# GIN pass of a graph network: sums in one quad bank, an f32 edge layer, a split second layer

**Trace summary.** How to read it: one execution, slowest core, us unless ns; L and a number is a source line. 1 busy time by engine, 2 the same in 40 slices (tenths; PEclk the granted TensorE clock), 3 DMA queues, 4 the chain that set the end, 5 groups by cost and what they waited for, 6 DMA issues and landing times. The chain is left out here.

```text
span 3808.9 us, 89464 instructions
## 1 busy us (share of the span) xinstructions
PE 3296.5 (87%) x25134; PEld 3161.6 (83%) x25134; DVE 2833.9 (74%) x7975; ACT 2835.5 (74%) x5811; POOL 2495.6 (66%) x2663
## 2 busy tenths in 40 slices
PE   3999999999999344447999999799999979999997
PEld 2999999999998344336999999799999979999997
DVE  4888888888886777774666666466666658888887
ACT  1666666666665578875878888578888859999999
POOL 4666666666662666646777777577777757777773
PEclk7999999999999555558999999999999989999999
DMA  3555555555552799996777777577777769999996
GB/s 94 160 161 165 164 162 164 165 162 161 166 162 96 265 344 343 339 322 196 242 233 238 240 238 224 182 239 237 237 240 238 235 196 303 303 296 302 296 299 212
DMA packets 654363, 858.86 MB, mean 225 GB/s; under 512 B 136335, under 2 KB 515882, under 8 KB 654256
## 3 DMA queue, kind: packets, MB, share of 16 engines
q1 hardware_dynamic: 556954, 652.14, 52.5%
q0 software_dynamic: 94080, 205.08, 19.3%
q10 hardware_dynamic: 3222, 0.43, 0.1%
HBM read 639.00 MB, written 257.52 MB: 235 GB/s over the span
## 5 line engine op out<-in xcount | busy, mean ns | idle before, releaser
L494 POOL DMA_INDIRECT rows<-gb_scratch,node_i x490 | 502.0, 1024 | 200.3 <-issue 133.5
L494 POOL DMA_INDIRECT rows<-x_scratch,node_i x490 | 500.1, 1021 | 187.6 <-issue 131.3
L494 POOL DMA_INDIRECT rows<-x_in,node_i x490 | 512.5, 1046 | 165.0 <-issue 124.4
L494 POOL DMA_INDIRECT rows<-ga_scratch,node_i x490 | 499.2, 1019 | 176.7 <-issue 129.2
L510 DVE TENSOR_SCALAR gcn_select<-iota,place 128x256 fp32r<-128x256 f32 (+2 forms) x980 | 367.8, 375 | 217.6 <-ACT gcn_rows_hi L1482 214.6
L526 PE MATMUL gcn_agg_ps<-gcn_select,gcn_rows_hi 128*128 128x256 f32 (+2 forms) x1960 | 502.5, 290 | 17.0 <-DVE gcn_rows_lo L1453 17.0
L540 PE MATMUL gcn_h_ps<-g_hi,gcn_agg_hi 128*128 128x256 f32 x1568 | 457.0, 291 | 63.7 <-ACT gcn_h_ps L1468 62.4
L526 PE MATMUL gcn_agg_ps<-gcn_select,gcn_rows_lo 128*128 128x256 f32 (+2 forms) x1960 | 484.1, 287 | 0.0
L988 ACT ACTIVATE h1t<-h1t_ps,b_sb 128x256 f32<-128x256 f32 x392 | 164.6, 471 | 423.8 <-PE h2t_ps L591 418.3
L540 PE MATMUL gcn_h_ps<-g_lo,gcn_agg_hi 128*128 128x256 f32 x1568 | 445.8, 284 | 0.0
L540 PE MATMUL gcn_h_ps<-g_hi,gcn_agg_lo 128*128 128x256 f32 x1568 | 445.0, 284 | 0.0
(11 more groups left out here) (191 smaller groups left out, 11461.0 us busy)
## 6 DMA issues: line engine op xcount, KB each, us to landing
own<-x_t_in SPq DMA_DIRECT2D x196, 256.0 KB, 2.7
h_scratch<-h2t SPq DMA_DIRECT2D x196, 256.0 KB, 2.9
h2t_in<-h_scratch SPq DMA_DIRECT2D x98, 512.0 KB, 5.1
x_sb<-x_q_in SPq DMA_DIRECT2D x98, 512.0 KB, 6.9
x_scratch<-x SPq DMA_DIRECT2D x98, 512.0 KB, 5.6
gcn_own<-x_scratch SPq DMA_DIRECT2D x98, 512.0 KB
ga_scratch<-gcn_h SPq DMA_DIRECT2D x98, 512.0 KB, 3.3
gcn_own<-ga_scratch SPq DMA_DIRECT2D x98, 512.0 KB
```

The costliest lines, as they stand in the source:

```text
L494: pool.indirect_dma_start(out=c["rows"][0:n, slot, b], out_offset=None, in_=source[:, :], in_offset=bass.IndirectOffsetOnAxis(ap=c["node"] ...
```

**Timings so far.**

- time, median of 3 runs: 3808.47 us (3804.52 to 3809.65)
- profiled execution: time / span: 3810.63 us / 3808.9 us
- TensorE busy in the span: 3296.5 us (87%)
- VectorE / ScalarE / GpSimd busy: 2833.9 / 2835.5 / 2495.6 us
- one quad of the GIN pass by TensorE's timeline: 500.26 to 511.97 us, 11.71 us
- msg_lo (L1109), 768 elements, mean: 958 ns
- gin_select (L557), 256 / 128 columns, mean: 350 / 321 ns
- h1t (L988), 256 columns, mean; two for each pair: 471 ns

**Task.**

```python
e = edge_attr @ W_edge + b_edge              # 50000 x 128 @ 128 x 256
msg = relu(x[src] + e)
agg = segment_sum(msg, dst, num_segments=50000)
h = (1.0 + eps) * x + agg
h = relu(h @ W1 + b1) @ W2 + b2              # 256 x 256 twice
h = relu((h - mean(h)) * rsqrt(var(h) + BN_EPS) * gamma + beta)
x = layernorm(x + h)
# then three GCN layers on x with the same edges, a residual and a layer norm
```

**Modification.** Three things in the GIN pass. The sums of both pairs of a quad go to one buffer of 512 columns per half (`agg_ps`), block by block in the spans that the later passes use: `SPAN = [(0, 256), (64, 320), (192, 512), (256, 512), (384, 512)]`; 20 matmuls per quad for 28, 5 selection operations for 7, and the buffer is no longer doubled (the sum waits for `h0` of the pair before). The edge layer multiplies `attr` and `w_edge` as full f32, so that `attr_hi` (ScalarE) and `attr_lo` (GpSimd) go. The second layer is three float32r products, for which ScalarE writes `h1t_hi` and `h1t` and VectorE subtracts them to `h1t_lo`. In TensorE's step the sum comes last and no longer first.

```diff
@@ -66,7 +66,7 @@
 U32 = mybir.dt.uint32
 
 
-SPLIT = ("w_edge", "w1", "g1", "g2", "g3")
+SPLIT = ("w1", "w2", "g1", "g2", "g3")
 
 
 class Pair:
...
@@ -494,10 +492,6 @@
             pool.indirect_dma_start(out=c["rows"][0:n, slot, b], out_offset=None, in_=source[:, :],
                                     in_offset=bass.IndirectOffsetOnAxis(ap=c["node"][0:n, quad, b:b + 1], axis=0),
                                     bounds_check=bound, oob_is_err=False).then_inc(gathered[slot], 16)
-        if beside is not None:
-            for q in range(2 * quad - 4, 2 * quad - 2):
-                if q >= 0:
-                    beside(q)
 
 
 SPAN = [(0, 256), (64, 320), (192, 512), (256, 512), (384, 512)]
...
@@ -542,35 +536,24 @@
     return last
 
 
-def tile_blocks(pair, j):
-
-    t = 2 * pair.odd + j
-    return range(max(t - 1, 0) - pair.odd, t + 2 - pair.odd)
-
-
 def select_matrices(nc, c, pair, select):
 
-
-    for b in range(FIRST + pair.odd):
-        tiles = [j for j in range(2) if b in tile_blocks(pair, j)]
-        first, end = tiles[0] * P, (tiles[-1] + 1) * P
-        last = nc.vector.tensor_scalar(select[:, b, first:end],
-                                       c["iota32"][:, pair.odd * PAIR + first:pair.odd * PAIR + end],
-                                       c["place"][:, bass.ds(pair.quad, 1), pair.odd + b], None, ALU.is_equal)
+    for k, b in enumerate(range(*pair.blocks)):
+        first, end = SPAN[b]
+        last = nc.vector.tensor_scalar(select[:, k, 0:end - first], c["iota32"][:, first:end],
+                                       c["place"][:, bass.ds(pair.quad, 1), b], None, ALU.is_equal)
     return last
 
 
 def sum_into_columns(nc, pair, out, select, parts):
 
-    blocks = range(FIRST + pair.odd)
-    for h in range(2):
-        for b in blocks:
-            tiles = [j for j in range(2) if b in tile_blocks(pair, j)]
-            first, end = tiles[0] * P, (tiles[-1] + 1) * P
+    for k, b in enumerate(range(*pair.blocks)):
+        first, end = SPAN[b]
+        for h in range(2):
             for n, rows in enumerate(parts):
-                last = nc.tensor.matmul(out[:, h, first:end], rows[:, pair.odd + b, h * P:(h + 1) * P],
-                                        select[:, b, first:end], start=h == 0 and b == 0 and n == 0,
-                                        stop=h == 1 and b == blocks[-1] and n == 1, skip_group_check=True)
+                last = nc.tensor.matmul(out[:, h, first:end], rows[:, b, h * P:(h + 1) * P],
+                                        select[:, k, 0:end - first], start=b == 0 and n == 0,
+                                        stop=b == BLOCKS - 1 and n == 1, skip_group_check=True)
     return last
 
 
...
@@ -841,19 +824,19 @@
         m = Memory(nc, stack)
         attr = m.sb("attr", [P, GROUP, FIRST * P])
         own = m.sb("own", [P, GROUP, 2, D])
-        attr_hi = m.sb("attr_hi", [P, 2, FIRST * P], F32R)
-        attr_lo = m.sb("attr_lo", [P, 2, FIRST * P], F32R)
         raw = m.sb("raw", [P, 2, FIRST, D])
         msg_hi = m.sb("msg_hi", [P, 2, BLOCKS, D], F32R)
         msg_lo = m.sb("msg_lo", [P, 2, BLOCKS, D], F32R)
-        select = m.sb("gin_select", [P, 2, FIRST + 1, PAIR], F32R)
+        select = m.sb("gin_select", [P, 2, FIRST, 320], F32R)
         h0 = m.sb("h0", [P, 2, 2, D])
         h0t_hi = m.sb("h0t_hi", [P, 2, 2, D], F32R)
         h0t_lo = m.sb("h0t_lo", [P, 2, 2, D], F32R)
         h1t = m.sb("h1t", [P, 2, 2, D])
+        h1t_hi = m.sb("h1t_hi", [P, 2, 2, D], F32R)
+        h1t_lo = m.sb("h1t_lo", [P, 2, 2, D], F32R)
         h2t = m.sb("h2t", [P, RING, 2, D])
         edge_ps = m.ps("edge_ps", [P, 2, 4, D])
-        agg_ps = m.ps("agg_ps", [P, 2, 2, D])
+        agg_ps = m.ps("agg_ps", [P, 2, QUAD])
         h1t_ps = m.ps("h1t_ps")
         h2t_ps = m.ps("h2t_ps")
         raw_place = m.sb("raw_place", [P, GROUP_QUADS, BLOCKS])
...
@@ -915,19 +898,7 @@
 
             @block.gpsimd
             def _(pool):
-                def split_attr(q):
-
-                    columns = (FIRST if q % 2 == 0 else BLOCKS - FIRST) * P
-                    pool.wait_ge(attr_rounded, q + 1)
-                    if q >= 2:
-                        pool.wait_ge(edge_done, q - 1)
-                    nc.gpsimd.tensor_tensor(attr_lo[:, q % 2, 0:columns], attr[:, q % GROUP, 0:columns],
-                                            attr_hi[:, q % 2, 0:columns].bitcast(F32), ALU.subtract)\
-                        .then_inc(attr_split, 1)
-
-                gather_quads(nc, pool, c, dram["x"], gathered, rows_added, 2, table_steps, split_attr)
-                for q in range(2 * NQ - 4, NP):
-                    split_attr(q)
+                gather_quads(nc, pool, c, dram["x"], gathered, rows_added, 2, table_steps)
 
             @block.tensor
             def _(pe):
...
@@ -938,23 +909,13 @@
                 last.then_inc(c["rows_in"], 16)
 
                 def step(at):
-                    if pair := at(6):
-                        b, half = pair.slot % 2, pair.quad_slot % 2
-                        pe.wait_ge(msg_split, pair.done())
-                        pe.wait_ge(select_done, pair.done())
-                        if pair.has(2):
-                            pe.wait_ge(h0_done, pair.before(2))
-                        sum_into_columns(nc, pair, agg_ps[:, b], select[:, b], [msg_hi[:, half], msg_lo[:, half]]).then_inc(agg_done, 1)
                     if pair := at(3):
                         b = pair.slot % 2
-                        pe.wait_ge(attr_split, pair.done())
+                        pe.wait_ge(loaded[pair.place], pair.group_landed(2))
                         pe.wait_ge(biased, pair.done())
-                        terms = products([attr_hi[:, b], attr_lo[:, b]], [c["w_edge_hi"], c["w_edge_lo"]])
                         for k in range(pair.new):
-                            for n, (a, w) in enumerate(terms):
-                                last = nc.tensor.matmul(edge_ps[:, b, k], a[:, k * P:(k + 1) * P], w[:],
-                                                        start=False, stop=n == len(terms) - 1,
-                                                        skip_group_check=True)
+                            last = nc.tensor.matmul(edge_ps[:, b, k], attr[:, pair.place, k * P:(k + 1) * P], c["w_edge"][:],
+                                                    start=False, stop=True, skip_group_check=True)
                         last.then_inc(edge_done, 1)
                     if pair := at(9):
                         b = pair.slot % 2
...
@@ -965,11 +926,18 @@
                             .then_inc(h1_done, 1)
                     if pair := at(11):
                         b = pair.slot % 2
-                        pe.wait_ge(h1_ready, pair.done())
+                        pe.wait_ge(h1_split, pair.done())
                         if pair.has(1):
                             pe.wait_ge(h2_ready, pair.before(1))
-                        dense_cols(nc, h2t_ps, [h1t[:, b]], [c["w2"]])\
+                        dense_cols(nc, h2t_ps, [h1t_hi[:, b], h1t_lo[:, b]], [c["w2_hi"], c["w2_lo"]])\
                             .then_inc(h2_done, 1)
+                    if pair := at(6):
+                        b, half = pair.slot % 2, pair.quad_slot % 2
+                        pe.wait_ge(msg_split, pair.done())
+                        pe.wait_ge(select_done, pair.done())
+                        if pair.has(1):
+                            pe.wait_ge(h0_done, pair.before(1))
+                        sum_into_columns(nc, pair, agg_ps, select[:, b], [msg_hi[:, half], msg_lo[:, half]]).then_inc(agg_done, 1)
 
                 pipeline(pe, step)
 
...
@@ -984,9 +952,11 @@
                         act.wait_ge(h1_done, pair.done())
                         if pair.has(2):
                             act.wait_ge(h2_done, pair.before(2))
-                        for h in range(2):
-                            last = nc.scalar.activation(h1t[:, b, h], h1t_ps[:, h], ACT.Relu,
-                                                        bias=c["b1"][:, h:h + 1])
+                            act.wait_ge(h1_split, pair.before(2))
+                        for out in (h1t_hi, h1t):
+                            for h in range(2):
+                                last = nc.scalar.activation(out[:, b, h], h1t_ps[:, h], ACT.Relu,
+                                                            bias=c["b1"][:, h:h + 1])
                         last.then_inc(h1_ready, 1)
                     if pair := at(12):
                         s = pair.slot
...
@@ -1006,12 +976,6 @@
                         nc.scalar.copy(h0t_hi[:, b], h0[:, b]).then_inc(h0_rounded, 1)
                     if pair := at(2):
                         b = pair.slot % 2
-                        act.wait_ge(loaded[pair.place], pair.group_landed(2))
-                        if pair.has(2):
-                            act.wait_ge(edge_done, pair.before(2))
```

(30 more changed lines are left out.)

**Effect.** The kernel now needs 3.2% less time.

The changed kernel takes 3685.19 us (median of 4 runs, 3683.0 to 3687.21) against 3809.06 us: a ratio of 0.9675, 95% interval 0.9658 to 0.9691, 124 us less. The profiled execution has a span of 3681.2 us against 3808.9.

What follows compares the result with a forecast made beforehand. TensorE was taken to set the GIN pass, its work falling from about 11.7 to 10.3 us per quad; at an expected 10.5 us per quad, 98 x 1.2 = 118 us less gave 3690 us, range 3655 to 3745.

Steps and rivals of the forecast that it cites:

- GpSimd's subtraction: GIN pass: without attr_lo, msg_lo of 512 elements gets some 0.7 us back and TensorE's small wait for it goes.
- The prices on TensorE: GIN pass, per quad: sums -0.9 us, second layer -0.6, edge layer +0.25; TensorE falls from about 11.7 to 10.3 us.
- The step that failed: GIN pass: the single sum buffer leaves the edge and both dense layers, over 3 us, for VectorE to read it.
- The slower ending that was named: GIN pass: sum buffer's handover and longer h1 chain in turn with TensorE; 12.1 us per quad, 3847 us; slower 0.04.

**Why the prediction was right, and where its reasons were not.**

**The main cause.** TensorE sets the GIN pass, and its work per quad falls from 11.3 us (measured with nothing in its way, in the kernel before without GpSimd's subtraction) to 10.3 us. That becomes time because two other things go with it. The sum now stands at the end of TensorE's step: with the sum put back to its head and all else as changed, the kernel took 3820.8 us against 3685.2. And GpSimd no longer subtracts beside VectorE: with the split edge layer put back it took 3755.8 us, and VectorE, busy for 692.8 of 700 us, had become the full engine.

**The prices on TensorE.** The prediction took 0.9 us off the sums, 0.6 off the second layer, and put 0.25 on the edge layer. Measured are 0.83, 0.57 and 0.27, and the quad went from 11.69 to 10.53 us where 10.5 was said. That the two agree so closely is in part luck. The prediction's terms, 1.25 us together, would leave 10.45 us of the 11.7 from which it started, and 10.15 once TensorE's wait of about 0.3 us is taken off; its 10.3 is neither, and no term leads from there to 10.5. Measured are 1.13 us off a work of 11.4 us (from the starts of the matmuls), and a wait of about 0.2 us that is left.

Full f32 against float32r was priced by the start-to-start times of the trace, 0.43 and 0.119 us for 256 columns, a ratio of 3.6. The Trainium skill, FP8 and Floating Point Precision, TensorE Precision Notes, states that a true FP32 product goes through the array in four passes; the trace comes near it, at 3.6 times a float32r product, with only two records for each product.

**GpSimd's subtraction.** The prediction said that msg_lo of 512 elements gets some 0.7 us back and that TensorE's wait for it goes. It went from 1379 to 679 ns. With the subtraction alone left out of the kernel before, TensorE had no gap and the kernel took 48 us less.

The timelines of the kernel before, and of the change with the split edge layer put back, show the two side by side:

```profile
504.38 1.01 POOL L924 TENSOR_TENSOR attr_lo<-attr,attr_hi 128x384 fp32r<-128x384 f32 x1
...
504.49 1.45 DVE L1109 SCALAR_TENSOR_TENSOR msg_lo<-raw,msg_hi 128x512 fp32r<-128x512 f32 x1 [0.32 <-ACT msg_hi L1025]
```

```profile
509.25 1.84 DVE L1107 SCALAR_TENSOR_TENSOR msg_lo<-raw,msg_hi 128x512 fp32r<-128x512 f32 x1
...
509.51 1.01 POOL L913 TENSOR_TENSOR attr_lo<-attr,attr_hi 128x384 fp32r<-128x384 f32 x1
```

VectorE's instruction, 0.68 us long without GpSimd's subtraction, ends 0.55 us behind GpSimd's in the first and 0.57 us behind it in the second, where it had begun 0.26 us ahead. The Trainium skill, SBUF — State Buffer, Who interferes with whom, states that a VectorE instruction with two SBUF inputs contends with a GpSimd instruction that reads SBUF, and that the port pair which they share is an exclusive lock. The trace agrees by these ends.

**The step that failed.** The prediction said of the single sum buffer that the edge and both dense layers, over 3 us, lie between two sums and leave VectorE time to read it. That is just as true with the sum at the head of the step, and there TensorE waited for this read: 82 us of waits for `h` in 800 us, and none in the changed kernel. What counts isn't the gap between two sums on TensorE. It is how much of TensorE's step lies between the end of the second layer, which frees the h1t buffer for ScalarE's next write and with it the whole row of h1t, h2t, h0t_hi, h0t_lo, bn_stats, msg_lo and h (5.9 us in the trace), and the sum that needs the end of this row. The move of the sum in the step stands in the diff, and the prediction gave it no price. It was worth 136 us there, more than the whole gain.

**The slower ending that was named.** The prediction named one: the sum buffer's handover and the longer h1 chain in turn with TensorE, 12.1 us per quad and 3847 us. That is what the change becomes without the move: 11.95 us and 3820.8 us. With the sum at the head, two of the parts were slower by themselves too: the sums alone took 3824.9 us and the second layer alone 3876.2 us, against 3804.4 of the kernel before. In both, TensorE waited for the end of such a row (its matmuls for `h` 45.0 us of 700 with the sums alone, and for msg_lo 73.9 with the second layer alone). But a lower granted clock and GpSimd's subtraction had their parts in these two, and their shares are not shown. The edge layer alone, at 3792.3 us, was 12 us faster. The three parts alone come to 20 - 12 + 72 = 80 us slower; together, with the sum moved, they are 124 us faster. TensorE's prices, 0.83 + 0.57 - 0.27 us per quad, come to 111 us faster either way: near for the whole change, far off for its parts one by one.

**What was left out of the sum.** The start: GpSimd's first subtraction stood behind the fifteen gathers of three quads, so that the first edge product began at 73.7 us; now it begins at 60.5 us. These 13 us, and a small wait of TensorE for ScalarE of about 0.2 us per quad, were not in the prediction by name. 98 x 1.16 = 114 us in the steady part, for 118 forecast, 13 at the start and 5 given back at the end of the pass make up the pass's gain of 122 us.

**Left open.** The sum's move alone, without the other parts, wasn't tried; with GpSimd's subtraction left out of the kernel before, TensorE had no gap at 11.31 us per quad for 11.69, so the move by itself can bring at most some 37 us in the steady part. Nor were the sums or the second layer tried alone with the sum last.

**What to carry to other kernels.**

When a full engine's work is cut, look for the chain through the other engines that releases it, and count how much of that engine's own step lies between the chain's start and its end; moving one block within the step can decide whether the cut is worth anything. Try the parts of a change together with the order that they need: one by one, with the order as it was, two of these three measured slower. Before moving work to an idle GpSimd, see what VectorE does at that moment: one microsecond there cost VectorE most of a microsecond here.

**What the runs showed that was not expected.**

- GpSimd's subtraction also slowed VectorE's selections, which read one SBUF tensor: 512 ns for 356 at 256 columns on average in the change with the split edge layer put back. Two of them took 0.53 us at 306.96 us, with no subtraction beside them, and 1.81 at 319.32, with one from 319.75 to 320.78. VectorE's bn_stats did not slow: at 508.68 us in the kernel before, within GpSimd's subtraction of 508.42 to 509.36, two took 0.75 us, and 0.74 in the changed kernel.
- GpSimd can be the one that is held up: in the kernel with the second layer alone its subtraction of 256 columns began at 504.76 us, behind VectorE's h1t_lo at 504.63, and took 1.76 us (1749 ns on average), where it takes 739 ns on average in the change with the split edge layer put back.
- In the kernel with the sums alone, TensorE's granted clock stood at 0.97 and 0.96 in the pass, where the kernel before had 0.99 and 1.00. Once in four quads TensorE was idle for about 2 us (1.91 us before 562.72), and then its 256-column products started 0.21 us apart for some 3.4 us, at the lower of the clock's two levels (1.2 and 2.4 GHz), where they start 0.12 us apart elsewhere. By an estimate from these starts that cost about 29 us between 200 and 1100 us, more than the 20 us by which this kernel was slower. The same count gives some 8 us of the 72 with the second layer alone, and some 9 of the 136 with the sum put back to the head: there the waits themselves are the larger part.
